# A delta rule's 16x16 triangular inversions: fifteen column steps, or two 8x8 corners and a block between them

### Which function is being tuned?

```python
def step(carry, ins):
    ...
    s = s * alpha[..., None]
    pred = jnp.einsum('bhk,bhkv->bhv', kt, s)
    s = s + (beta * kt)[..., None] * (vt - pred)[:, :, None, :]
    out = jnp.einsum('bhk,bhkv->bhv', qt, s)
    return ((s, mem), out)
...
_, y = jax.lax.scan(step, (s0, m0), xs)
```

### Which lines change?

The 16x16 system of each partition is split in 8x8 quarters. The two corners on the diagonal are inverted together, by seven column steps whose instructions take both corners as one more dimension of the access pattern. The quarter between them is then made by two products, each as one multiplication of 8x8x8 elements and one sum over the last dimension. `scaled_system` keeps only the corners and no sign; the sign goes into `ALU.subtract` and `negate=True`. `scaled_system`, `product` and `joined` are one buffer for both pairs in place of two. `Gb` and `system` get some elements more, so that both corners can be had by one pattern. TensorE's wait ahead of twelve `warm` matmuls is on the 10th step of the solve and not on the 14th.

```diff
 
     z = Core()
     z.CT_low, z.CT4, z.CT5, z.Y = ([s.sb(f"{n}{y}", [P, HB, T]) for y in range(NT)] for n in ("CT_low", "CT4_", "CT5_", "Y"))
-    z.Gb = [s.sb(f"Gb{p}", [P, BLOCK, BLOCK]) for p in range(2)]
+    z.Gb = [s.sb(f"Gb{p}", [P, BLOCK + 1, BLOCK]) for p in range(2)]
     return z
 
 
@@ -1812,9 +1812,20 @@
               [products[y // 2][:, y % 2, :].rearrange("p (n c) -> p n c", n=HB)] for y in range(NT)]
 
     compact = two("compact", [P, 2 * HB, BLOCK + 1])
-    system, scaled_system, product = (two(n, [P, BLOCK, c]) for n, c in (("system", BLOCK + 1), ("scaled_system", BLOCK),
-                                                                         ("product", BLOCK)))
-    Gb, G_rows = z.Gb, two("G_rows", [P, BLOCK, BLOCK])
+    HALF = BLOCK // 2
+    system_store = two("system", [P, 2 * HALF * (BLOCK + 2)])
+    system = [m[:, 0:BLOCK * (BLOCK + 1)].rearrange("p (j i) -> p j i", i=BLOCK + 1) for m in system_store]
+    scaled_system, product = [s.sb("scaled_system", [P, 2, HALF, HALF])] * 2, [s.sb("product", [P, HALF * HALF * HALF])] * 2
+    joined = [s.sb("joined", [P, HALF, HALF])] * 2
+    Gb, G_rows = [m[:, 0:BLOCK, :] for m in z.Gb], two("G_rows", [P, BLOCK, BLOCK])
+
+    def corners(flat_ap, pitch):
+
+        return flat_ap.rearrange("p (q r) -> p q r", q=2)[:, :, 0:HALF * pitch].rearrange(
+            "p q (a b) -> p q a b", b=pitch)[:, :, :, 0:HALF]
+
+    Gb_corners = [corners(m[:, :, :].rearrange("p a b -> p (a b)"), BLOCK) for m in z.Gb]
+    system_corners = [corners(m[:, :], BLOCK + 1) for m in system_store]
 
     back, back_t = ([log_q[p][:, h * 2 * HB * BLOCK:(h + 1) * 2 * HB * BLOCK].rearrange("p (n c) -> p n c", c=BLOCK)
                      for p in range(2)] for h in range(2))
@@ -1842,7 +1853,7 @@
     systems_out, systems_in = [k.delta_sems[f"systems_out{p}"] for p in range(2)], k.delta_sems["systems_in"]
     blocks_out, blocks_back, turned_out, turned_back = (
         [k.delta_sems[f"{n}{p}"] for p in range(2)] for n in ("blocks_out", "blocks_back", "turned_out", "turned_back"))
-    SOLVE_STEPS = 2 * BLOCK - 1
+    SOLVE_STEPS = 2 * (HALF - 1) + 5
     has_g = lambda x: (g_expanded, upto(x)) if x < 2 else (g_expanded_late, x - 1)
     has_gt = lambda x: (gt_expanded, upto(x)) if x < 2 else (gt_expanded_late, x - 1)
     block = s.block()
@@ -2176,7 +2187,7 @@
         level(3, 1)
         pe.wait_ge(ct_kept[1], upto(2))
         pe.wait_ge(pt_kept[1], upto(2))
-        pe.wait_ge(solving, 14)
+        pe.wait_ge(solving, 10)
         k.warm(level_bank(2, 3), 12)
         level(2, 3)
         level(3, 2)
@@ -2644,24 +2655,47 @@
             dve.wait_ge(systems_in, 16 * (p + 1))
             dve.wait_ge(cleared, 3 * NT + 2)
             s_of = system[p][:, :, BLOCK]
-            dve.scalar_tensor_tensor(scaled_system[p][:, :, :], system[p][:, :, 0:BLOCK], -1.0,
-                                     s_of.unsqueeze(1).to_broadcast([P, BLOCK, BLOCK]), ALU.mult, ALU.mult).then_inc(system_scaled, 1)
+            if p:
+                dve.wait_ge(solving, p * SOLVE_STEPS)
+            dve.tensor_tensor(scaled_system[p][:, :, :, :], system_corners[p],
+                              s_of.rearrange("p (q i) -> p q i", q=2).unsqueeze(2).to_broadcast([P, 2, HALF, HALF]), ALU.mult
+                              ).then_inc(system_scaled, 1)
             dve.tensor_copy(Gb[p][:, :, :].rearrange("p c i -> p (c i)")[:, 0:BLOCK * BLOCK:BLOCK + 1], s_of
                             ).then_inc(solving, 1)
 
         def solve_column(p, j):
 
             done = p * SOLVE_STEPS
-            cols, below = j + 1, BLOCK - 1 - j
-            t = product[p][:, 0:cols, 0:below]
+            cols, below = j + 1, HALF - 1 - j
+            shape = [P, 2, cols, below]
+            t = product[p][:, 0:2 * cols * below].rearrange("p (q c i) -> p q c i", q=2, c=cols)
             if j == 0:
                 dve.wait_ge(system_scaled, p + 1)
             dve.wait_ge(solving, done + 2 * j + 1)
-            dve.tensor_tensor(t, Gb[p][:, 0:cols, j].unsqueeze(2).to_broadcast([P, cols, below]),
-                              scaled_system[p][:, j:j + 1, j + 1:BLOCK].to_broadcast([P, cols, below]), ALU.mult
+            dve.tensor_tensor(t, Gb_corners[p][:, :, 0:cols, j].unsqueeze(3).to_broadcast(shape),
+                              scaled_system[p][:, :, j:j + 1, j + 1:HALF].to_broadcast(shape), ALU.mult
                               ).then_inc(solving, 1)
             dve.wait_ge(solving, done + 2 * j + 2)
-            dve.tensor_tensor(Gb[p][:, 0:cols, j + 1:BLOCK], Gb[p][:, 0:cols, j + 1:BLOCK], t, ALU.add).then_inc(solving, 1)
+            here = Gb_corners[p][:, :, 0:cols, j + 1:HALF]
+            dve.tensor_tensor(here, here, t, ALU.subtract).then_inc(solving, 1)
+
+        def join_corners(p):
+
+
+            done = p * SOLVE_STEPS + 2 * (HALF - 1) + 1
+            shape = [P, HALF, HALF, HALF]
+            products = product[p][:, :].rearrange("p (a b k) -> p a b k", a=HALF, b=HALF)
+            dve.wait_ge(solving, done)
+            dve.tensor_tensor(products, system[p][:, 0:HALF, HALF:BLOCK].rearrange("p k i -> p i k").unsqueeze(2).to_broadcast(shape),
+                              Gb[p][:, 0:HALF, 0:HALF].unsqueeze(1).to_broadcast(shape), ALU.mult).then_inc(solving, 1)
+            dve.wait_ge(solving, done + 1)
+            dve.tensor_reduce(joined[p][:, :, :], products, AX_X, ALU.add, negate=True).then_inc(solving, 1)
+            dve.wait_ge(solving, done + 2)
+            dve.tensor_tensor(products, joined[p][:, :, :].rearrange("p m c -> p c m").unsqueeze(2).to_broadcast(shape),
+                              Gb[p][:, HALF:BLOCK, HALF:BLOCK].rearrange("p m i -> p i m").unsqueeze(1).to_broadcast(shape), ALU.mult
+                              ).then_inc(solving, 1)
+            dve.wait_ge(solving, done + 3)
+            dve.tensor_reduce(Gb[p][:, 0:HALF, HALF:BLOCK], products, AX_X, ALU.add).then_inc(solving, 1)
 
         def solve_end(p):
             dve.wait_ge(solving, (p + 1) * SOLVE_STEPS)
@@ -2670,9 +2704,10 @@
         def solve_part(p, n, of):
             if n == 0:
                 solve_start(p)
-            for j in range(n * (BLOCK - 1) // of, (n + 1) * (BLOCK - 1) // of):
+            for j in range(n * (HALF - 1) // of, (n + 1) * (HALF - 1) // of):
                 solve_column(p, j)
             if n == of - 1:
+                join_corners(p)
                 solve_end(p)
 
         def add_gt(x):
```

### Where does the old version spend its time?

The page is one execution under the profiler, slowest core; times in us unless marked ns, Lnnn a source line. Parts: engine busy times, 40 slices in busy tenths (PEclk is TensorE's granted clock), DMA queues, the critical chain, the costliest instruction groups (busy, mean ns, idle before and its releaser), DMA issues. The chain is left out here.

```text
span 385.0 us, 9031 instructions; the slowest of 8 cores (378.2 to 385.0 us)
## 1 busy us (share of the span) xinstructions
PE 306.1 (80%) x3651; PEld 205.8 (53%) x3651; DVE 222.7 (58%) x579; ACT 166.9 (43%) x340; POOL 99.4 (26%) x115
## 2 busy tenths in 40 slices
PE   7999699688856778987761776867989988878994
PEld 5456465245434465454531454646767856544982
DVE  2799540467047624468989499989792533225112
ACT  3435434435354674468861030206516334552342
POOL 3587523064033030002201548523002000001000
PEclk9999969969999999999995568699967999998999
DMA  7500000060000000020000000204121008500000
GB/s 184 105 15 3 2 4 3 11 172 4 1 0 1 2 2 2 0 77 6 1 0 2 0 2 3 31 1 71 20 42 17 3 11 238 190 0 1 2 2 27
DMA packets 35427, 12.09 MB, mean 31 GB/s; under 512 B 23984, under 2 KB 33400, under 8 KB 35386
## 3 DMA queue, kind: packets, MB, share of 16 engines
q1 hardware_dynamic: 35026, 11.24, 12.5%
q10 hardware_dynamic: 360, 0.27, 0.3%
HBM read 10.44 MB, written 1.06 MB: 30 GB/s over the span
## 5 line engine op out<-in xcount | busy, mean ns | idle before, releaser
L50 PE MATMUL psum<-idle 128*128 128x512 bf16 x162 | 47.1, 403 | 3.8 <-PEq L65 1.6
L2073 PE MATMUL psum<-dr_kq,dr_kSq 64*64 64x64 f32 (+1 forms) x640 | 26.6, 245 | 12.3 <-DVE dr_kq L2602 9.4
L2073 PEld LDWEIGHTS psum<-dr_kq,dr_kSq 64*64 64x64 f32 (+1 forms) x640 | 24.3, 152 | 15.7 <-issue 15.4
L50 PEld LDWEIGHTS psum<-idle 128*128 128x128 bf16 x162 | 15.3, 103 | 21.1 <-issue 9.6
L2421 POOL TENSOR_TENSOR dr_kSq<-dr_kSq,dr_decay 128x256 f32<-128x256 f32 x16 | 13.9, 883 | 28.2 <-PE psum L2073 28.2
L1596 DVE SCALAR_TENSOR_TENSOR dr_spent<-dr_charge 128x32 f32<-128x32 f32 x63 | 14.0, 223 | 2.1
L1592 DVE SCALAR_TENSOR_TENSOR dr_charge<-dr_spent,dr_charge 128x32 f32<-128x32 f32 x64 | 13.7, 214 | 1.8
L953 POOL TENSOR_TENSOR xattn_exp<-xattn_exp,xattn_row_inv 128x512 f32<-128x512 f32 x8 | 8.2, 1043 | 20.2 <-DVE xattn_row_inv L929 20.2
L2433 POOL TENSOR_TENSOR dr_pairs<-dr_kSq 128x512 f32<-128x512 f32 x4 | 5.0, 1275 | 32.0 <-ACT dr_kSq L2249 32.0
L256 PE MATMUL psum<-attn_k,attn_q 32*64 32x64 f32 x512 | 9.5, 226 | 3.8 <-issue 3.3
L2602 DVE TENSOR_TENSOR dr_kq<-dr_kq,dr_decay 128x512 f32<-128x512 f32 x16 | 12.5, 800 | 0.0
(11 more groups left out here) (429 smaller groups left out, 809.7 us busy)
## 6 DMA issues: line engine op xcount, KB each, us to landing
experts_w<-in_L_ffn_w_dram SPq DMA_DIRECT2D x16, 256.0 KB, 6.7
room<-in_L_attn_Wff_dram SPq DMA_DIRECT2D x3, 256.0 KB, 3.4
systems_dram<-dr_compact SPq DMA_DIRECT2D x2, 136.0 KB, 1.8
dr_system<-systems_dram SPq DMA_DIRECT2D x2, 136.0 KB, 4.1
attn_x_rows<-in_x_dram SPq DMA_DIRECT2D x1, 256.0 KB, 4.1
attn_wq_rows<-in_L_attn_Wq_dram SPq DMA_DIRECT2D x1, 256.0 KB, 5.0
attn_wk_rows<-in_L_attn_Wk_dram SPq DMA_DIRECT2D x1, 256.0 KB, 6.3
attn_wv_rows<-in_L_attn_Wv_dram SPq DMA_DIRECT2D x1, 256.0 KB, 7.4
```

Source lines behind the costliest of these rows:

```text
L50: self.nc.tensor.matmul(out, self.idle[:, :], self.idle[:, :].unsqueeze(1).to_broadcast([P, 512 // P, P]), start=True, stop=True)
L2073: last = nc.tensor.matmul(out[into[j], :, n, :], kS[x][r, n, keys], rhs[r, :, 1, :, :], start=True, stop=True)
```

### How fast was the old version?

| | before |
|---|---|
| median of 3 runs | 387.57 us (384.59 to 387.6) |
| the profiled execution, its slowest core's span | 385.0 us (its cores 378.2 to 385.0) |
| busy: TensorE, VectorE, ScalarE, GpSimd | 80%, 58%, 43%, 26% |
| mean granted TensorE clock of the 8 cores | 0.902 to 0.932 |
| first solve on VectorE, from its scaling to its last copy | 249.04 to 259.42 us |
| second solve on VectorE | 274.41 to 283.94 us |
| delta rule's last instruction on VectorE | ends at 314.4 us |

### What was expected?

VectorE's gapless in-order list, holding both solves, was taken to bound the stretch. 8.1 - 3.2 - 3.2 + 0.3 = 2.0 us per solve, 4.0 for both, up to 6 on the slowest core: 387.6 - 4.8 = 382.8 us, range 379.8 to 386.6.

### Faster or slower?

Change in run time: -0.7%.

The changed kernel takes 383.12 us (median of 20 runs, 380.65 to 392.14), the kernel before 386.87 us (median of 20, 382.21 to 391.25). The ratio is 0.993 with a 95% interval of 0.9905 to 0.9956, which is 2.7 us less (1.7 to 3.7). Single executions in which a die or one core took much longer than usual are left out of ratios (3 of the 20 of the change; in the experiments late and merges_early 4 of 12 and 7 of 13, their profiled executions among them), and as more such are among the 20 of before (five lie over 1.5% above its fastest), the ratio says 2.7 us and the medians 3.75.

The account below looks back on a forecast made before the run.

Parts of the forecast that it names:

- 2.0 us less per solve, 4.0 us for both: VectorE's two 16x16 solves: fewer column instructions and halved scaling, less the added join, save 2.0 us each.
- TensorE resumes about 4.5 us earlier: TensorE's 2.54 us idle wait for add_gt(1), now behind four columns instead of ten, ends about 4.5 us earlier.
- The blocks come back about 4 us earlier: The second solve's blocks, back at 291.08 us before the change, return about 4 us earlier.
- With the idle wait gone part of that loss should go too: Slowest core's TensorE, at half clock through 285 to 290 us, regains part: up to 6 us saved instead of 4.
- TensorE idles for the blocks, its clock falls in the tail: Opposing case: 12 us of tail work at half rate costs 6 us, strided reductions double; 389 us, no separate chance given.

Follow-up runs that it names:

- late: Changed kernel with add_gt(1) and subtract(0) moved between the join's first sum and second product in the second solve; 0.9988 of the time before, median 385.2 us.
- merges_early: Changed kernel with merge_pt(0, 3) and merge_pt(0, 4) put ahead of the second solve; 0.992 of the time before, median 386.7 us.

### Why was the prediction right, and where it was not?

**The main cause of what was gained is that the new solve is shorter, by 1.0 us in the first solve and 0.9 us of work in the second; on the mean of the eight cores this is worth about 1.5 us.** In the kernel's own time, that of its slowest core, the change took 2.7 us off (ratio 0.993). Two pairs of kernels, each measured side by side, differ in the solve with TensorE's release nearly alike. With `add_gt(1)` late in the second solve the new solve gave 1.35 us on the mean core, and with TensorE's idle waits filled by warm matmuls 1.65 us. A third pair, with `add_gt(1)` early, gave 1.5 us, from runs of two occasions (each ± 0.3 to 0.4). The order alone, old solve and `add_gt(1)` behind five columns in place of ten, gave a ratio of 1.001 (0.9968 to 1.0052). On the slowest core the evidence is weaker. The new solve with `add_gt(1)` where it had stood in time took 0.9988 of the time before (0.9946 to 1.003), which is not clear of nothing. With the waits filled the ratios were 0.9987 with the old solve and 0.9906 with the new. The 1.1 us by which the slowest core gained more than the mean core is not explained.

**The total.** 382.8 us was forecast, with 379.8 to 386.6, and 383.12 was measured. The size was too high: 4.8 us less was forecast, and the ratio says 2.7 (1.7 to 3.7). With it went the chances: 0.58 was given to over 1% faster, and 0.7% came, which had 0.36. The time came close partly because the median of before was taken as 387.6 us from three runs, and twenty gave 386.9.

**"2.0 us less per solve, 4.0 us for both": the step that failed.** The first solve got 1.0 us shorter on the mean of eight cores. Two terms were mis-sized, on the cores whose rows are shown. The 14 column instructions were put at 3.2 us and took 3.97 in the first solve, as two of them took 0.46 and 0.65 us. The join (the two products and two sums that make the block between the corners) was put at 3.2 us and took 3.61. Its four terms as stated, 2 x 0.68 + 2 x 1.03, add up to 3.4 and not 3.2, so that part of the miss is a slip in the sum. That 3.4 came near is luck, as both kinds were mis-sized in opposite ways: the products took 1.02 and 1.09 us, since their operands step 8, 16 or 17 words from element to element, and the sums 0.69. With the summed index outermost in the products it was the other way about, 0.69 us for the products and 1.01 to 1.04 for the sums. The scaling fell by 0.2 us and not 0.3. The second solve saved 0.9 us of work, but from its start to its end it went from 9.6 to 9.45 us only, as VectorE, now ahead of TensorE, waited on five of the eight cores 1.0 to 1.6 us in the midst of it, for the matmuls (`corrected(0)`) that its `subtract(0)` reads. The second solve was to start 2 us earlier, and started 1.5 us earlier.

**"TensorE resumes about 4.5 us earlier": right in kind, 3.6 us in size, and given back.** TensorE started `read_v(1)`, the matmuls that need `add_gt(1)`, 3.6 us sooner, counted from the first solve's start. But then it stopped for 2.0 to 2.4 us ahead of `outputs(0)`, on all eight cores, for `merge_pt(0, 4)`, a masked copy that VectorE does behind the second solve. `couple(2)`, the first matmuls that need the second solve's blocks, came 2.2 us sooner. With that copy and the one ahead of it put in front of the second solve a shorter wait, 1.3 us, came at the next instruction of VectorE that TensorE needs. This is where the rest of the expected gain went: VectorE goes through its list in order, the whole list up to there was what TensorE waited for, and the second solve's end had come 1.6 us sooner and not 4.

**"The blocks come back about 4 us earlier": 1.3 us.** The second solve that makes them ended only 1.6 us sooner.

**"With the idle wait gone part of that loss should go too": partly.** The mean time at half clock between the second solve's start and `couple(2)` went from 6.4 to 4.7 us in one profiled execution each, and the longest from 13.7 to 10.2. With the wait of either kernel filled by warm matmuls it was none on any core, so the loss goes with the wait, though whether the idle time or the work that the warm matmuls add makes the difference is not told apart; the new wait took over the part of the old. Filling was worth about 1 us on the mean core of either kernel. The slowest core gained 1.1 us more (2.7) than the mean core (1.6). That fewer cores lose much of the clock would do that, but the two figures come from runs of different occasions, which may make up to 0.5 us of it, and the rest is about the size of the intervals; it stays open. The 4.8 us of the forecast was chosen between 4 and 6 and not worked out.

**"TensorE idles for the blocks, its clock falls in the tail": not seen in the change.** In its profiled execution no core lost the clock behind `couple(2)`. Two kernels without the wait of 2.0 to 2.4 us ahead of `outputs(0)`, one with `add_gt(1)` put late again and one with the two masked copies put early, had one or two of eight cores at half clock for 20 us there, and these ended 9 to 10 us behind cores of the same execution that had been equally far at `couple(2)`. Both are single executions of 389 us, longer than the median of their kernels, so that it is not shown that the order of the instructions brought it about. Only in one of the two did TensorE idle for the blocks first (1.0 us); in the other it had stood idle for less than 0.5 us. The price forecast for it, 6 us, was too low for such a core; how often it comes was not measured.

### What carries over to other kernels?

Where an engine waits for an instruction of an in-order engine, look for what it will need next from the same list: the wait is for the list, and taking one item forward only moves the wait. A change on the waited-for engine is worth what its list gets shorter, here 1.6 us where 4 were expected. When replacing many short instructions by few long ones, price the long ones by a row with the same step between elements, not the same number of elements.

### What did the runs show of the hardware?

- A float32 VectorE instruction of 512 elements takes 0.69 us when its streams run word by word, and 1.01 to 1.09 us when a source steps over words at each element, for multiplications and sums alike; a source that repeats one word costs nothing (0.69 us).
- The granted clock went to 0.50 behind idle waits of 1.3 to 3.2 us of TensorE, on some cores and not on others with the same wait, and stayed at 1.00 on all eight when warm matmuls filled them. The Trainium skill ("TensorE: Matmul & The Clock Gate", section "HAM oscillation — how this bites in real kernels") describes the same, a clock that is halved when TensorE waits and is paid for in the work behind the wait; the stretches at 0.50 above agree. The waits of its example are longer, about 3 to 5 us for a DMA.
- Half clock lasted 20 us on three cores of two long executions, with TensorE listed as busy throughout, and on two of the three it began with no wait over 0.5 us ahead of it. What set it off and what held it there is open.
